# A small network moved, in two batches, beside attention and filter work

## The chip, the cores and the metric

The kernel runs on one core of one Trainium2 chip. The time is the device time of one execution in microseconds (us); smaller is better. Three runs of the kernel before took 446.56, 446.59 and 446.8 us, median 446.59.

## The reference

The input x is 8 images of 128 channels on a 32x32 grid, in float32. Two blocks follow each other.

The first is attention, per image: group norm over 16 groups, then q, k, v and output projections of 128x128, and

```
att = softmax(einsum('bci,bcj->bij', q, k) * c**-0.5, axis=2)
x1  = x + conv1x1(einsum('bcj,bij->bci', v, att), wp, bp)
```

The second is a filter in the frequency domain whose 7x7 kernel depends on the image:

```
xf = fftshift(fft2(x1)); mag = abs(xf).mean(channels)
params = relu(centre7x7(mag) @ w1 + b1) @ w2 + b2      # 3 numbers an image
k = anisotropic gaussian(params), divided by its sum    # 49 taps an image
filt = conv2d(real and imaginary part, k, zero padding)
out = ifft2(ifftshift(wr @ filt)).real + x1
```

So nothing of the filter of an image can be finished before that image's 49 taps are known, and the taps come from its own magnitudes.

## The kernel before, in words

TensorE multiplies in a float32 form with a high and a low part, so each product is three (`passes`). Attention is software-pipelined (`attention`): iteration b does the scores of image b in 8 tiles of 128 queries, and the value products, output projection, residual and frequency features of image p = b-1. In a tile t TensorE makes scores(t), VectorE the row maximum (`row_max`, L1075), ScalarE `exp` (L823), VectorE the reciprocal of the sum (L1080), POOL the scaling (`scale`, L1434), TensorE the transposes of tile t-2 (L467), ScalarE and VectorE their high and low parts (`et_hi`, L832, `et_lo`, L1090). The order on each engine is written out by hand; an engine runs its list in order, and semaphores hold it back.

`features`/`analysis` (L521) turn x1 of an image into a row block R: sums for the border and, in `FR`, the real and imaginary parts of the 25 independent frequencies near the centre.

Iteration B has no image of its own (`cur` false): it is the tail with the second half of image 7's value products, its output projection and its features. After it comes the network for all 8 images at once, one dependent piece after another, over four engines: squares (L1233, L1235), square root on ScalarE (L934, its table load at L888, the load back to Exp at L938), channel mean, hidden layer, parameters (TensorE), then `mlp_kernel`, some 30 dependent VectorE instructions on [49, 8] with one power on POOL in the middle (L1506), an Exp, the sum, and K3, the taps in three parts. `kernel_and_borders` multiplies K3 with the table gam: 14 products with weights of 112 columns and 49 with 49 columns, for the border correction.

Then `synthesis`: step i = 0 to 7 filters image i. A step of TensorE is z(i,0), r3(i+1), z(i,1), v3, khat (twice), vt of image i+1, mix(i,0), rt(i+2), mix(i,1). VectorE adds (`z_sum`, `result`), ScalarE and POOL split and multiply (`z_hi`, `z_lo`, `k_x1`, `khat_copy`). Steps 1 to 4 are a hardware loop, the others are written out. Tables for synthesis (syn, gam) are fetched by POOL's DMA queue in the tail and after it, into buffers of attention (`carve`); SP's queue writes the output of each image when its step is done.

Of the kernel before, what the change touches and what calls it, by code (L numbers as in the profile page):

```python
# [35 lines left out]
N = SIDE * SIDE  # L36
# [64 lines left out]
GAM = 2 * NZ * CH  # L101

# [12 lines left out]
def shape_tables():  # L115
# [74 lines left out]
    for i, (a, b) in enumerate(taps):  # L190
        for third in (0, K_MID, K_LO):
# [12 lines left out]
    return {"anah": ana_hi, "anal": ana_lo, "synh": syn_hi,  # L204
            "synl": np.ascontiguousarray(syn_lo[:, 0:T_COS]), "gam": gam_hi,
# [3 lines left out]
def attention_filter_kernel(nc, x, norm_w, norm_b, wq, bq, wk, bk, wv, bv, wp, bp, w1, b1, w2, b2,  # L209
                            wr, xt, anah, anal, synh, synl, gam, misc, out):  # L210
# [3 lines left out]
    with ExitStack() as ctx:  # L214
# [23 lines left out]

        WRAW = E[:, 0:5 * P].rearrange("p (i c) -> p i c", i=5)
# [42 lines left out]
        K3_AT = 96  # L282
# [17 lines left out]
        KB = carve(P)[0]  # L300
        GAM3R, GAMR = carve(NK * NK)
        GAM3R, GAMR = GAM3R[0:K_ROWS, :], GAMR[0:K_ROWS, 0:GAM]
        KHAT, KX, ZF, GF = E[:, 0:N], E[:, N:2 * N], E[:, 2 * N:3 * N], E[:, 3 * N:3 * N + 4 * CH]
        RST = T[:, 0:4 * P]
        R3S = T[0:NK, 4 * P:5 * P]
        G3S = T[0:NK, 7 * P:8 * P]
        GC = T[0:CH, 5 * P:5 * P + B * 4 * NZ]
        G3C = E[0:NK, 3 * N + 4 * CH:3 * N + 4 * CH + B * NK]

        names = """
            d_x0 d_xs d_xt d_w d_w2 d_vec d_misc d_ana d_syn d_mlp d_gam d_out
# [6 lines left out]
            v_m2 a_mag p_c25 v_c25 p_hid v_hid p_par v_ml v_n2 g_nr a_lam v_ex a_ex p_sum v_k  # L321
            p_k3 a_k3 v_k3 g_g3z p_g v_g
            g_rst p_rt a_rth v_rtl p_r3 a_r3 v_g3s p_v3 a_v3h v_v3l v_gf a_gh v_gl p_vt a_vth v_vtl
# [11 lines left out]
        def attention(run, eng):  # L335
            run(0, True, False, True)
            with eng.Fori(1, B - 1) as b:
                run(b, True, True, True)
            run(B - 1, True, True, False)
            run(B, False, True, False)  # L340

        def synthesis(first, step, eng):
            first()
            step(0, 3)
            with eng.Fori(1, B - 3) as i:
                step(i, 3)
            for i in range(B - 3, B):
                step(i, B - 1 - i)  # L350
# [41 lines left out]
        def _(pe):  # L392
# [141 lines left out]
            def rt(n):  # L534

                pe.wait_ge(s["g_rst"], 2 * n + 2)
                if is_later(n):
# [9 lines left out]
            def r3(n, after_mix=True):  # L547

                pe.wait_ge(s["v_rtl"], n + 1)
                pe.wait_ge(s["d_syn"], 32)  # L550
                if after_mix:
                    pe.wait_ge(s["v_o"], 2 * n - 3)
                m = 0
                for c in range(2):
                    w = slice(T_PR + c * P, T_PR + (c + 1) * P)
                    d_ = slice((2 + c) * P, (3 + c) * P)
                    for a, r in passes(SYH[0:CH, w], SYL[0:CH, w], RTH[0:CH, d_], RTL[0:CH, d_]):
# [992 lines left out]
```

## Time and profile before

| | us |
|---|---|
| median of 3 runs | 446.59 |
| profiled execution | 444.7 |
| its span, first to last instruction | 442.9 |
| TensorE busy | 411.5 (93%) |
| VectorE busy | 308.1 (70%) |
| ScalarE busy | 245.8 (55%) |
| POOL busy | 224.4 (51%) |

Busy time is the time in which an engine executes an instruction. The page also cuts the span into 40 slices and gives the busy share in tenths, and below it the clock that TensorE was granted in tenths of full speed:

```profile
PE   4879999999999999999999999999996199999995
...
DVE  2769698858859884894889499587633534767755
...
PEclk9989999999999999999999999999999656989998
```

PE is TensorE, DVE is VectorE. A slice is 11 us. Slices 31 and 32 are the tail's end and the network.

### The profile page before, as it was taken

To read this page: it belongs to the slowest core of one execution; us is meant where nothing else is said; L and a number is where in the kernel's file an instruction comes from. 1 tells how busy PE (TensorE), PEld (TensorE's weight loads), DVE (VectorE), ACT (ScalarE), POOL (GpSimd) and SP (SyncE) were. 2 spreads that over 40 slices of the span, in tenths; PEclk is the share of its full clock that TensorE was granted. 3 is DMA by queue.
4 is the path that set the end of the run, shared out by engine and by line. 5 is a ranking of instruction groups with operands and counts; after the bars stand their busy time and mean duration, and the time that the engine had idled before them with its cause. 6 is when DMAs were issued, how large, how long until landed. Compare 5 with 4: busy or idle time off the path is not lost.

```text
span 442.9 us, 7023 instructions
## 1 busy us (share of the span) xinstructions
PE 411.5 (93%) x2269; PEld 343.1 (77%) x2269; DVE 308.1 (70%) x573; ACT 245.8 (55%) x444; POOL 224.4 (51%) x181
## 2 busy tenths in 40 slices
PE   4879999999999999999999999999996199999995
PEld 2458788888888888888888888888875188888884
DVE  2769698858859884894889499587633534767755
ACT  1467677655747775674677466567542114544551
POOL 0076557636725862673577167456521213765660
PEclk9989999999999999999999999999999656989998
DMA  4900520100010010001001000100053200111112
GB/s 109 371 1 2 194 100 0 49 0 0 0 47 0 0 47 0 0 0 47 0 0 47 0 0 0 49 1 0 2 185 94 45 1 1 48 47 63 79 49 95
DMA packets 6350, 19.66 MB, mean 44 GB/s; under 512 B 1664, under 2 KB 2304, under 8 KB 5856
## 3 DMA queue, kind: packets, MB, share of 16 engines
q1 hardware_dynamic: 4240, 12.53, 7.9%
q0 software_dynamic: 800, 6.29, 4.4%
q10 hardware_dynamic: 1296, 0.66, 0.5%
q8 instruction: 8, 0.13, 0.1%
q14 instruction: 6, 0.05, 0.0%
HBM read 15.28 MB, written 4.19 MB: 44 GB/s over the span
## 4 chain that ended last, share of the span: by engine, by line
PE 87%; DVE 6%; ACT 4%; POOL 1%; DMA 1%; issue 1%; POOLq 0%; ACTq 0%
PE PS L394 65%; PE PS L467 12%; PE PS L521 7%; PE PS L512 2%; DMA MISC<-in_misc 1%; PE PS L543 1%; DVE ETL L1090 1%; ACT E L823 1%; ACT ETH L832 1%; DVE NMX L1075 1%; POOL E L1434 0%; POOL ML L1506 0%; DVE XTL L1095 0%; ACT KH L817 0%; ACT QH L817 0%
## 5 line engine op out<-in xcount | busy, mean ns | idle before, releaser
L1434 POOL TENSOR_TENSOR E<-E,RI 128x1024 f32<-128x1024 f32 x64 | 124.7, 1949 | 111.1 <-DVE RI L1080 111.1
L1075 DVE TENSOR_REDUCE NMX<-PS 128x1 f32<-128x1024 f32 x64 | 77.8, 1216 | 35.0 <-PE PS L394 34.4
L823 ACT ACTIVATE E<-PS,NMX 128x1024 f32<-128x1024 f32 x64 | 71.5, 1118 | 35.9 <-DVE NMX L1075 35.7
L832 ACT ACTIVATE ETH<-PS 128x512 fp32r<-128x512 f32 x128 | 69.7, 597 | 35.8 <-PE PS L467 35.4
L1090 DVE TENSOR_TENSOR ETL<-PS,ETH 128x512 fp32r<-128x512 f32 x128 | 81.9, 681 | 8.5 <-ACT ETH L832 7.7
L467 PE MATMUL PS<-MISC,E 128*128 128x128 f32 x512 | 67.8, 275 | 3.0 <-POOL E L1434 2.1
L467 PEld LDWEIGHTS PS<-MISC,E 128*128 128x128 f32 x512 | 59.5, 142 | 13.8 <-POOL E L1434 4.7
L394 PE MATMUL PS<-ETH,VH 128*128 128x512 f32 x128 | 54.6, 427 | 0.4 <-DVE ETL L1090 0.4
L394 PE MATMUL PS<-ETH,VL 128*128 128x512 f32 x128 | 50.4, 394 | 0.0
L394 PE MATMUL PS<-ETL,VH 128*128 128x512 f32 x128 | 50.1, 391 | 0.0
L394 PE MATMUL PS<-KH,QH 128*128 128x512 f32 x128 | 41.7, 407 | 2.1 <-ACT E L823 1.2
L394 PE MATMUL PS<-KL,QH 128*128 128x512 f32 x128 | 40.3, 396 | 0.0
L394 PE MATMUL PS<-KH,QL 128*128 128x512 f32 x128 | 40.1, 395 | 0.0
L394 PE MATMUL PS<-ETH 112*112 112x128 f32 (+5 forms) x128 | 40.0, 330 | 0.0
L394 PE MATMUL PS<-ETH,ETL 112*112 112x128 f32 (+3 forms) x112 | 34.7, 309 | 0.0
L1465 POOL TENSOR_TENSOR ETL<-E,ETH 128x512 fp32r<-128x512 f32 x14 | 18.4, 1316 | 22.3 <-ACT ETH L865 22.3
L394 PE MATMUL PS<-ETL,ETH 112*112 112x128 f32 (+3 forms) x96 | 29.5, 307 | 0.0
L1459 POOL TENSOR_TENSOR E<-E,X 128x512 f32<-128x512 f32 x16 | 20.3, 1283 | 18.1 <-ACT E L860 18.1
L394 PEld LDWEIGHTS PS<-KL,QH 128*128 128x128 f32 x128 | 24.1, 190 | 5.9 <-DVE KL L1069 0.6
L394 PEld LDWEIGHTS PS<-KH,QL 128*128 128x128 f32 x128 | 24.3, 190 | 5.4
L394 PEld LDWEIGHTS PS<-ETH,VL 128*128 128x128 f32 x128 | 24.0, 188 | 5.6
L394 PEld LDWEIGHTS PS<-ETH 112*128 112x128 f32 (+3 forms) x128 | 25.1, 200 | 3.6 <-DVE ETL L1117 0.2
(187 smaller groups left out, 766.7 us busy)
## 6 DMA issues: line engine op xcount, KB each, us to landing
XTF<-in_xt SPq DMA_DIRECT2D x8, 512.0 KB, 3.3
X<-in_x SPq DMA_DIRECT2D x7, 512.0 KB, 7.6
out<-X SPq DMA_DIRECT2D x7, 512.0 KB, 2.6
ANH<-in_anah POOLq DMA_DIRECT2D x1, 1320.0 KB, 6.9
ANL<-in_anal POOLq DMA_DIRECT2D x1, 1320.0 KB, 9.3
ETH<-in_synh POOLq DMA_DIRECT2D x1, 1264.0 KB, 5.7
ETH<-in_gam POOLq DMA_DIRECT2D x1, 900.4 KB, 8.1
ETL<-in_synl POOLq DMA_DIRECT2D x1, 752.0 KB, 6.9
```

Of the source, the lines that this page charges most:

```text
L394: return pe.matmul(o, a, b_, start=start, stop=stop)
L467: ins = pe.transpose(bank(ET_BANK + k)[:, j * P:(j + 1) * P], E[:, c0:c0 + P], eye)
L512: ins = pe.transpose(bank(MISC_BANK)[:, j * P:(j + 1) * P], T[:, c0:c0 + P], eye)
L521: ins = pe.matmul(o[:, at:at + width], a, r, start=t == FIRST and n == 0, stop=t == LAST and n == 2, skip_group_check=True)
L543: ins = pe.transpose(bank(4)[0:CH, i * P:(i + 1) * P], RST[:, c * CH:(c + 1) * CH], eye)
L823: act.activation(E[:, (t % 4) * N:(t % 4 + 1) * N], s_bank(t), ACT.Exp, bias=NMX[:, t % 2:t % 2 + 1], accum_out=RS[:, t % 4:t % 4 + 1]).th ...
L832: act.activation(et[:, h, 4 * k:4 * k + 4, i * P:(i + 1) * P], bank(ET_BANK + k).rearrange("p (j n) -> p j n", j=4), ACT.Copy).then_inc(s[ ...
L1075: dve.tensor_reduce(NMX[:, t % 2:t % 2 + 1], s_bank(t), AX.X, ALU.max, negate=True)\
L1090: TT(etl[part], bank(ET_BANK + k).rearrange("p (j n) -> p j n", j=4), eth[part].bitcast(F32), ALU.subtract).then_inc(s["v_lo"], 1)
L1434: TT(e, e, RI[:, t % 4:t % 4 + 1].broadcast_to([P, N]), ALU.mult)\
L1459: TT(KX[:, d_], KHAT[:, d_], X[:, bass.ds(n * N + h * HALF, HALF)], ALU.mult)\
L1465: TT(ZL[:, d_], ZF[:, d_], ZH[:, d_].bitcast(F32), ALU.subtract)\
```

## The change

The network is made in two batches, images 0 to 5 (batch 0) and 6 and 7 (batch 1), and cut into pieces that are put between other work:

- Batch 0 in iteration 7, the attention of the last image: squares and square root at its head, `centre`, `hidden`, `parameters` on TensorE in tiles 0 and 1, VectorE's chain in five parts ahead of `row_max` in tiles 3 to 7, the power on POOL behind `scale` of tile 4, sum and thirds around `analysis(6)`, the borders in the tail.
- Batch 1 in steps 0 to 4: `centre` in step 0, hidden layer, parameters, parts 1 and 2 in step 1, parts 3 to 5 in step 2 (POOL's power between z_lo(2,0) and z_lo(2,1)), sum and thirds in step 3, borders in step 4.
- The tail is a list of its own (`tail`), and it holds the work of `first` (rt, r3, v3, khat, vt of image 0) and z(0,0). Iteration B and the `cur` cases are gone.
- All steps are written out; no loop is left in `synthesis`.
- Buffers are laid by phase (`over`): the syn and gam tables, staging and results of the synthesis share memory with buffers of attention that are free earlier, and the cosine table shares XTF. Four DMAs on POOL fetch them: cos in tile 6 of image 7, gam after the last scale, near and far parts of syn after it.
- G3S is copied by ScalarE (`g3_copy`) and no longer by VectorE (L1132 before).
- ScalarE loads the tables Sqrt and Exp once a batch.

The core of the diff:

```diff
+BATCHES = ((0, B - 2), (B - 2, B))
-    with eng.Fori(1, B - 3) as i:
-        step(i, 3)
+def synthesis(tail, step):
+    tail(B - 1)
+    for i in range(B):
+        step(i, min(3, B - 1 - i))
...
 # TensorE, iteration 7 (not nxt)
+if not nxt and t == 0:
+    centre(0, bank(MISC_BANK))          # waits a_mag
+if not nxt:                             # t == 1
+    hidden(0, ...); values(p, 0, 3); parameters(0, ...)
...
+    kernel_sum(0, bank(0))              # then analysis(p)
+    kernel_thirds(0, bank(0))
...
 # TensorE
+def tail(p):
+    values(p, 0, 2); transposes(p, 7)
+    border_one(0, bank(LAST_U_BANK))    # waits v_k3, d_gam
+    values(p, 0, 3); rt(0); values(p, 1, 0); out_project(p, 0)
+    values(p, 1, 1); border_two(0, ...); x1_transposes(p, 0)
+    values(p, 1, 2); r3(0); khat(0, 0); values(p, 1, 3)
+    v3(0); khat(0, 1); features (first half); out_project(p, 1)
+    vt(0); x1_transposes(p, 1); rt(1); z(0, 0)
+    features (second half)
+def step(i, more):
+    if i > 0: z(i, 0)
+    r3(i + 1); z(i, 1)
+    if i in (1, 3, 4): pe.wait_ge(s["v_o"], 2 * i)
+    if i == 1: hidden(1)
+    if i == 3: kernel_sum(1)
+    if i == 4: border_one(1); border_two(1)
+    v3(i + 1); khat(i + 1, 0); khat(i + 1, 1)
+    if i == 0: centre(1)
+    if i == 1: parameters(1)
+    if i == 3: kernel_thirds(1)
+    vt(i + 1); mix(i, 0); rt(i + 2); mix(i, 1)
...
 # VectorE, iteration 7, at the head of tile t
+if t == 2: params(0, mb)
+if t == 3: kernel_chain(0, 1)
+if t == 4: kernel_chain(0, 2)
+if t == 5: kernel_chain(0, 3)           # waits g_nr, POOL's power
+if t == 6: kernel_chain(0, 4)
+if t == 7: kernel_chain(0, 5)
...
 # VectorE, step
+    z_sum(i, 0); g_lo(i + 1)
+    if i == 2: kernel_chain(1, 3)
+    z_sum(i, 1); v3_lo(i + 1)
+    if i == 1: params(1, o)
+    g_full(i + 2)
+    if i == 1: kernel_chain(1, 1)
+    if i == 2: kernel_chain(1, 4)
+    vt_lo(i + 1)
+    if i == 1: kernel_chain(1, 2)
+    if i == 2: kernel_chain(1, 5)
+    result(i, 0); rt_lo(i + 2); result(i, 1)
...
 # ScalarE
+def magnitudes(g):                      # head of iteration 7; step 0 after r3_copy(1)
+    act.wait_ge(s["v_m2"], 2 * g + 2)
+    act.activation(FR[:, b0:b1, NF:2 * NF], FR[:, b0:b1, 0:NF], ACT.Sqrt)
+    act.activation(UNUSED[:], ONE[:], ACT.Exp)
...
 # POOL
+scale(b, t)
+if not nxt and t == 4: angle_root(0)
+if not nxt and t == 6: pool.dma_start(COS[:], cos)
+def tail(p):
+    pool.wait_ge(s["p_s"], TILES * B)
+    pool.dma_start(GAMT[...], gam); rst(0)
+    pool.dma_start(SY[:, 0:S_U], syn[:, 0:S_U])
+    pool.dma_start(SY[:, S_U:S_END], syn[:, S_U:S_END])
+    pool.memset(G3S, 0.0); keep_x1(p, 0); rst(1); k_x1(0, 0); k_x1(0, 1); keep_x1(p, 1); rst(2)
```

## Rows read from the trace of the kernel before

**Rows 1.** Windows of TensorE's hole: stretch, length, busy by engine, clock, DMA share, GB/s
```profile
321.20:369.30 48.10, 33.27 (x212) 27.84 (x210) 18.43 (x62) 12.57 (x25) 7.90 (x13) 0.75 0.26 75
343.00:355.00 12.00, 2.37 (x30) 1.91 (x30) 6.43 (x41) 2.46 (x6) 2.32 (x3) 0.60 0.21 45
```

**Rows 2.** Timeline of TensorE: start, length, instruction, idle before it
```profile
299.90 0.71 PE L394 MATMUL PS<-KH,QH 128*128 128x512 f32 x2
...
303.77 0.48 PE L394 MATMUL PS<-KH,QH 128*128 128x512 f32 x1
...
317.28 0.45 PE L521 MATMUL PS<-ANH,XTH 128*128 128x386 f32 x1 [0.34 <-DVE XTL L1095]
...
321.18 0.40 PE L394 MATMUL PS<-ETH,VH 128*128 128x512 f32 x1
...
369.28 0.79 PE L394 MATMUL PS<-ETH 112*128 112x512 f32 x1
...
379.55 0.40 PE L394 MATMUL PS<-ETH 112*128 112x512 f32 x1
```

**Rows 3.** Chain of waits: start, length, what
```profile
281.39 3.80 PE PS L521 x24
...
290.19 2.74 PE PS L394 x12
...
397.70 8.12 PE PS L394 x50
```

**Rows 4.** Groups by line, TensorE, 355 to 363
```profile
L394 PE MATMUL PS<-K,ETH 96*49 96x8 f32 x49 | 4.2, 224 | 0.0
L394 PE MATMUL PS<-K,ETL 96*112 96x16 f32 x14 | 2.8, 335 | 0.5 <-DVE K L1117 0.5
```

**Rows 5.** Timeline of POOL, the last scale
```profile
316.29 1.90 POOL L1434 TENSOR_TENSOR E<-E,RI 128x1024 f32<-128x1024 f32 x1 [1.57 <-DVE RI L1080]
```

**Rows 6.** DMA issues: KB each, median us to landing
```profile
ANH<-in_anah POOLq DMA_DIRECT2D x1, 1320.0 KB, 6.9
...
ETH<-in_gam POOLq DMA_DIRECT2D x1, 900.4 KB, 8.1
```

**Rows 7.** Groups by line, VectorE, image 7 (286 to 318)
```profile
L1090 DVE TENSOR_TENSOR ETL<-PS,ETH 128x512 fp32r<-128x512 f32 x16 | 10.2, 680 | 0.0
L1075 DVE TENSOR_REDUCE NMX<-PS 128x1 f32<-128x1024 f32 x8 | 9.7, 1217 | 7.0 <-PE PS L394 7.0
```

**Rows 8.** Timeline of VectorE, kernel chain: first, beside pow, last
```profile
345.84 0.17 DVE L1272 SCALAR_TENSOR_TENSOR ML<-ML 49x16 f32<-49x16 f32 x1
...
347.77 0.41 DVE L1296 TENSOR_SCALAR ML<-ML 49x8 f32<-49x8 f32 x1
...
352.52 0.16 DVE L1333 TENSOR_TENSOR ML<-ML 49x8 f32<-49x8 f32 x1
```

**Rows 9.** Groups by line, POOL
```profile
L1415 POOL TENSOR_TENSOR GD<-GS,MINUS_HALF 128x1 f32<-128x1 f32 x8 | 4.4, 555 | 18.0 <-DVE GS L1004 18.0
...
L1506 POOL TENSOR_TENSOR ML<-ML,PLUS_HALF 49x8 f32<-49x8 f32 x1 | 1.7, 1676 | 8.5 <-DVE ML L1290 8.5
```

**Rows 10.** VectorE and POOL in SBUF at once: one line's durations, then timelines
```profile
L1132 DVE COPY T<-E x8: 197/1279/1284, 363.0 to 420.6; 49x98 f32<-49x98 f32 x4, 49x98 f32 x4
...
375.73 0.63 DVE L1124 TENSOR_TENSOR E<-T,MISC 112x448 f32<-112x448 f32 x1
376.27 1.28 DVE L1132 COPY T<-E 49x98 f32<-49x98 f32 x1
...
L1465 POOL TENSOR_TENSOR ETL<-E,ETH x14: 1270/1277/1374, 374.1 to 429.0; 128x512 fp32r<-128x512 f32 x14
...
376.12 1.37 POOL L1465 TENSOR_TENSOR ETL<-E,ETH 128x512 fp32r<-128x512 f32 x1 [0.76 <-ACT ETH L865]
```

**Rows 11.** Timeline of ScalarE, a table load and the next
```profile
343.47 1.28 ACT L938 ACT_TABLE_LOAD   x1
344.76 0.20 ACT L938 ACTIVATE UNUSED<-ONE 128x1 f32<-128x1 f32 x1
```

**Rows 12.** Windows: clock in two stretches
```profile
386.50:389.90 3.40, 3.40 (x11) 2.73 (x10) 2.09 (x4) 1.44 (x3) 2.70 (x4) 0.51 0.00 0
358.40:372.80 14.40, 13.79 (x83) 11.88 (x82) 5.48 (x12) 3.90 (x8) 3.19 (x4) 0.50 0.00 0
```

More of the change, by code:

```diff
@@ L339, in attention, with batch_of @@
             run(B - 1, True, True, False)
[L340 to L346, printed above, removed]
[L347 to L350 removed]
+        def synthesis(tail, step):
+            tail(B - 1)
+            for i in range(B):
+                step(i, min(3, B - 1 - i))
+        def batch_of(n):
+            return 0 if n < BATCHES[0][1] else 1
         def xt_half(k):
@@ L760, in step @@
+                if i == 1:
+                    hidden(1, small)
+                if i == 3:
+                    kernel_sum(1, small)
+                if i == 4:
+                    border_one(1, small)
+                    border_two(1, small)
                 if more:
@@ L767, in step @@
                     rt(i + 2)
+                if i == 0:
+                    pe.wait_ge(s["v_c25"], 2)
+                if i == 1:
+                    pe.wait_ge(s["v_par"], 2)
+                if i == 3:
+                    pe.wait_ge(s["v_k3"], 2)
+                if i == 4:
+                    pe.wait_ge(s["v_g3"], 2)
                 mix(i, 1, last=more == 0)
-            synthesis(first, step, pe)
+            synthesis(tail, step)
         @block.scalar
@@ L954, in first @@
                 khat_copy(0, 1)
                 k_hi(1)
+                g3_copy(1)
+                vt_hi(0)
+                misc_hi(XTH[:, 4:8, :], "p_xt", 2 * p + 2, "a_xh")
                 rt_hi(1)
+                g_hi(1)
+                z_hi(0, 0)
+                features_copy(p, LAST_U_BANK)
+            small = bank(MIX_BANK[1])
             def step(i, more):
+                if more and i > 0:
+                    g_hi(i + 1)
                 if more:
-                    g_hi(i + 1)
@@ L961, in step @@
                     r3_copy(i + 1)
-                z_hi(i, 0)
+                if i > 0:
+                    z_hi(i, 0)
+                else:
+                    magnitudes(1)
                 if more:
@@ L965, in step @@
                 z_hi(i, 1)
+                if more > 1 and i != 4:
+                    g3_copy(i + 2)
                 if more:
@@ L974, in step @@
                     rt_hi(i + 2)
-            synthesis(first, step, act)
+                if i == 1:
+                    lam(1)
+                if i == 2:
+                    kernel_exp(1)
+            synthesis(tail, step)
         @block.vector
@@ L1207, in image @@
                     if prev and t == 5:
-                        if not cur:
-                            rt_lo(0)
-                        out_lo(p, 1, pv)
+                        out_lo(p, 1)
                     if nxt and t == 6:
@@ L1368, in first @@
                 g_full(0)
+                rt_lo(0)
+                residual(p, 0)
                 g_lo(0)
-                g3_columns()
-                g3_copy(0)
+                g3_columns(0, u)
+                misc_lo(XTL[:, 0:4, :], XTH[:, 0:4, :], "a_xh", 2 * p + 1, "v_xl")
+                g_full(1)
+                out_lo(p, 1, LAST_PV_BANK)
                 v3_lo(0)
-                g_full(1)
-                g3_copy(1)
+                residual(p, 1)
                 vt_lo(0)
+                misc_lo(XTL[:, 4:8, :], XTH[:, 4:8, :], "a_xh", 2 * p + 2, "v_xl")
@@ L1397, in step @@
                 result(i, 1)
-            synthesis(first, step, dve)
+            synthesis(tail, step)
         @block.gpsimd
@@ L1522, in step @@
                     rst(i + 3)
-            synthesis(first, step, pool)
+            synthesis(tail, step)
 _ORDER = ["x", "L0_conv_norm_w", "L0_conv_norm_b", "L0_conv_wq", "L0_conv_bq", "L0_conv_wk",
```

823 lines of the change are left out of this document (487 added, 336 removed).

## The prediction

> **What bounds the kernel now.** I read the slices first: TensorE busy to about 320 us, a dip, then busy again. The windows give the dip its size [rows 1]: from 321.2 to 369.3 TensorE is busy 33.3 of 48.1 us at a mean clock of 0.75, and of 343 to 355 it works 2.4 us. The start times of TensorE [rows 2] set the ends: the analysis of image 6 starts at 317.28, the tail's first value product at 321.18, step 0's first z product at 369.28, step 1's at 379.55. So tail, network and step 0 take 58.4 us. The chain of waits [rows 3] prices full-clock work: 24 analysis products 3.80, 12 products of 512 columns 2.74 (0.23 each), one whole step 8.12 + 0.44 for the four transposes. Outside the hole TensorE is the bound, with nothing to spare, and any wait there costs its full length.
>
> **1. The hole closes: -23.1.** The network no longer stands between tail and step 0. New TensorE work from the first value product to step 1's z at full clock: 36 value products 8.2, 8 E transposes 0.9, 6 projections 1.4, 8 x1 transposes 0.9, analysis 3.8, one whole step 8.6, the first step's own rt, r3, v3, khat, vt 4.2 (half a step), centre 0.15. The borders of batch 0: 14 weights of 112 columns and 49 of 49 columns took 2.8 and 4.2 us at half clock [rows 4]; by weight size, at full clock, 1.4 + 2.1 = 3.5 (bounds 3.5 and 7.0). Sum 31.6. Waits left: border_one needs the gam table, whose DMA stands on POOL behind the last scale, which ended at 318.2 [rows 5], 3.0 ahead of TensorE's first value product. Landing 6.9 (1320 KB) to 8.6 (gam before, both parts, 8.1 from the second issue) [rows 6] later, it is there 3.9 to 5.6 after that product, while TensorE wants it at 2.3: 1.6 to 3.3 idle, I take 2.0. z(0,0) waits 0.55 for the VTH/VTL pair behind vt(0); v3_hi(1) stands behind ScalarE's two table loads in step 0: 1.15. 31.6 + 2.0 + 0.55 + 1.15 = 35.3; 58.4 - 35.3 = 23.1. The rest of the tail (out_hi, out_lo, residual, x1, XTH, XTL) is late by nothing, since features, v3, khat, vt lie between. The near and far tables land behind gam, about 8 us after the first product, wanted at 15 and 24.
>
> **2. Image 7, by VectorE: +14.2.** VectorE's loop per tile there is row_max 1.22, et_lo 1.28 (second of a pair overlapped), an exp wait 0.15 and the reciprocal 0.1 [rows 7]: 2.75. The chain parts are put in front of row_max, and TensorE's next transposes wait for et_lo. The chain ran from 345.84 to 352.68 [rows 8], less 1.9 of pow wait with 0.45 of work beside it: 5.4, by parts 1.1, 1.2, 1.5, 1.1, 0.7 with 0.8 for params. Tiles 1 to 7 with out_lo, residual and misc_lo (0.70 to 0.75 each): 3.65, 3.55, 4.6, 4.8, 8.3, 4.7, 4.1 = 33.7. TensorE's pace there was about 4 a tile (scores(4) at 299.90, scores(5) at 303.77 [rows 2]), so VectorE sets it. Tile 5 is long because part 3 waits for pow, which POOL runs behind scale(4): 1.90 + pow. Pow took 1.676 for 8 columns and 0.555 for one [rows 9], so 1.36 for six: 3.3 of waiting. Queued behind that wait on VectorE are part 3, row_max(5), et_lo(3) and out_lo(1), and for them wait exp(5), TensorE's transposes(4) and its second projection. From 290.6 the 33.7 end at 324.3, 7.0 behind 317.28.
> On top comes the port. A VectorE copy 49x98 in SBUF takes 0.20 alone and 1.28 when POOL's two-input op is running: it started at 376.27, POOL at 376.12, and both end at 377.5 [rows 10]. And POOL's own op was 1.37, against a median 1.277, where VectorE's two-input op (375.73, 0.63) was there first. Each chain part follows the reciprocal that releases a 1.90 scale, so its first op runs and the next waits: 1.35 (params), 1.75, 1.85, nothing in part 3 (pow is waited for anyway), 1.1, 1.1 (out_lo or residual pass first) = 7.2. Against it: a tensor_scalar 49x8 beside the running pow took 0.41, not 1.6 [rows 8]. Bounds 0 and 7.2; I take 7.2, since scale streams for its whole length as the op at 376.12 does. 7.0 + 7.2 = 14.2.
> The Trainium skill ("SBUF — State Buffer", Who interferes with whom) says that a VectorE op with two SBUF inputs contends with POOL ops reading SBUF, and that the one that comes second blocks fully. No row shows a small two-input op coming second; by that rule the term is 7.2, and without it 0.
> ScalarE's Sqrt and Exp loads stand ahead of exp(7,0): 1.28, and the next op starts 0.01 after its end [rows 11]. If the first load runs under the wait, nothing is late, else 0.8; I take 0. The Trainium skill ("ScalarE: Activation LUTs", What ACT_TABLE_LOAD costs) adds a drain of 1.38 to each load; the trace has none, and with two of them the time would be 2.8 longer.
>
> **3. Small TensorE pieces in images 6 and 7: +0.5** (12 one-column products are in the start at 290.6; sum, thirds 0.5).
>
> **4. Steps.** Step 1: relu wait 0.3, r3 behind rt_lo 0.4, and VectorE's params copy, g_full and part 1 meet z_lo(1,1) and the two k_x1 (1.3 each), of which vt_lo's slack of about 0.7 hides some: +2.8 (0.7 without the port). Step 2: POOL's pow stands behind z_lo(2,0): z_sum to 3.15 after the step's start, z_hi 0.65, z_lo 1.3, pow 0.72, part 3 1.5, z_sum(2,1), v3_lo: vt's second half at 8.4, not 5.3: 3.1; backlog of step 1 0.8, part 4 beside z_lo(2,1) 0.7: +4.6. Step 3: waits for the norm 0.6. Step 4: borders of batch 1, a second 3.5. The g3 copy moved to ScalarE takes 1.28 off VectorE, which is not the bound in plain steps: 0. Unrolled steps: nothing in the last steps before, which were unrolled too; 0. SP's output DMAs move with their steps.
>
> **5. Clock: +3.0.** From 386.5 to 389.9 the clock was 0.51, after 3 us of 128-column products (v3, khat, vt) and dense work since; from 358.4 to 372.8 it stayed 0.50 though TensorE was busy 13.8 of 14.4 us with small products [rows 12]. A half-rate stretch of 3.4 us costs 1.7. Before there are two in the steps. After, step 2 (idle) and step 4 (6.5 us of small products) get theirs surely, step 4 perhaps two, steps 0, 1, 3 each perhaps: some 6.1 against 3.1. Bounds 0 and +8.
>
> **Sum.** -23.1 + 14.2 + 0.5 + 2.8 + 4.6 + 0.6 + 3.5 + 3.0 = +6.1. The profiled execution took 444.7 (span 442.9 and 1.8 around it), so 450.8; the median 446.59 is 1.9 above it: 452.7 us.
>
> **Rivals.**
> A, not slower: small VectorE ops slip in between POOL's reads, as the 0.41 beside pow says; the 1.28 copy speaks against. Then 7.0 for image 7, 0.7 and 3.1 for steps 1 and 2, clock 4.1 (TensorE is the bound again, so half clock costs more): -23.1 + 7.0 + 0.5 + 0.7 + 3.1 + 0.6 + 3.5 + 4.1 = -3.6: 443.0. The blocks counted are 7.2 + 2.1 + 1.5 = 10.8, and between forecast and rival the time moves by 9.7 with them: it decides once they come to under 4.0.
> B, as A, and the clock falls in step 4 alone (2.6 against 3.1 before, -0.5 instead of +4.1, so -8.2): 438.4. For it: four of six plain steps keep full clock. Against: the waits are longer than any in the steps now.
> C, the clock stays half from step 0 to 3 as it did from 358.4 to 372.8: five more stretches of 1.7, 461. For it: that stretch. Against: dense z products raised it at 372.8.
> Each batch of the network stays in the path in another form (pow gate, borders twice) in all cases; that it doesn't leave the hole at all I exclude, since the tail waits for v_k3 alone, made in image 7.
>
> **Chances.** Forecast 0.53, A 0.32, B 0.08, C 0.07. The forecast's own range is 447 to 458. Two in ten left out: 438 to 458. What this kernel can tell from no change is 0.2%, 0.9 us. A lies to 0.8 on the faster side: faster 0.34, same 0.08, slower 0.58.
>
> **What would show it.** Right: two-input ML ops of 1 to 2 us beside scale in image 7; row_max(5) some 5 us behind the reciprocal of tile 4; the first tail product near 336; a TensorE idle of 2 us ahead of the 112-column weights; a wait of 3 us in step 2's vt; 6.5 us of small products in step 4 and half clock after. Wrong: ML ops of 0.16 to 0.25 throughout (A), TensorE unbroken in image 7, or a tail longer than 35.3 from its first product to step 1.

## The result: slower, by more than was forecast

The changed kernel takes 459.72 us (median of 10 runs, 455.6 to 461.65) against 446.33 for the kernel before (10 runs, 441.02 to 446.8). The ratio is 1.0318, with a 95% interval of 1.0269 to 1.0367. The forecast was 452.7, range 438 to 458: the sign is right, the size is not. The profiled execution took 460.13 with a span of 458.1, so the span grew by 15.2 where the sum said 6.1. Of all runs below, one of fill_waits (467.21), one of combo1 (449.25) and one of the kernel before (447.6) fell into a second, slower state, and the ratios leave them out.

Stages are named by the work of TensorE that opens them: "analysis(6)" is the first product of the analysis of image 6, "z(i,0)" the first product of step i. A plain step takes 8.55 us.

The page after, slices of TensorE and of its granted clock (40 slices of 11.5 us, tenths):

```profile
PE   4879999999999999999999999968689998999995
PEclk9999999999999999999999999997987999577699
```

The hole in TensorE is gone, as meant: between the first and the last slices the lowest is a 6, where one stood at 1 before. (The 6s of slices 27 and 29 are image 7, where TensorE waits for VectorE.) In its place the clock line has 5, 7, 7, 6 in the steps (slices 35 to 38), and a 7 each in image 7 and in the tail (28 and 31). The timeline of TensorE gives the borders of the stages. It has to be held against [rows 2], and the lines stand in the same order: analysis of image 6, first value product of the tail, border_one, step 0, steps 1 to 5, with batch 1's borders in step 4.

```profile
333.09 0.48 PE L532 MATMUL PS<-ANH,XTH 128*128 128x386 f32 x1 [0.51 <-DVE XTL L1233]
...
339.05 0.50 PE L405 MATMUL PS<-ETH,VH 128*128 128x512 f32 x1
...
343.17 1.99 PE L405 MATMUL PS<-K,GAMT 96*112 96x12 f32 x12 [1.59 <-DMA GAMT<-in_gam]
...
366.52 0.74 PE L405 MATMUL PS<-SY,VTH 112*128 112x512 f32 x2 [0.39 <-DVE VTL L1255]
...
378.13 0.63 PE L405 MATMUL PS<-SY,VTH 112*128 112x512 f32 x2
...
389.11 0.73 PE L405 MATMUL PS<-SY,VTH 112*128 112x512 f32 x2 [1.56 <-DVE VTL L1255]
...
404.01 1.05 PE L405 MATMUL PS<-SY,VTH 112*128 112x512 f32 x2
...
415.41 0.63 PE L405 MATMUL PS<-SY,VTH 112*128 112x512 f32 x2
...
418.89 3.98 PE L405 MATMUL PS<-K,GAMT 96*112 96x4 f32 x63
...
431.73 0.92 PE L405 MATMUL PS<-SY,VTH 112*128 112x512 f32 x2
```

| stage (TensorE) | before | after | change | forecast |
|---|---|---|---|---|
| start of analysis(6) | 317.28 | 333.09 | +15.8 | +14.2 |
| from there to the first tail product | 3.90 | 5.96 | +2.1 | +0.5 |
| first tail product to z(1,0) | 58.4 | 39.1 | -19.3 | -23.1 |
| z(1,0) to z(5,0), four steps | 35.8 | 53.6 | +17.8 | +14.5 |
| z(5,0) to the end | 27.6 | 26.4 | -1.2 | 0 |
| span | 442.9 | 458.1 | +15.2 | +6.1 |

The miss of 9.1 is 1.6 + 1.6 + 3.8 + 3.3 - 1.2: no single stage holds it. What the second, third and fourth share is seen in the windows (columns as in [rows 1]: length, busy by engine, granted clock):

```profile
333.00:337.00 4.00, 3.91 (x15) 3.91 (x16) 1.64 (x6) 0.28 (x1) 1.43 (x2) 0.57 0.54 127
344.00:350.00 6.00, 6.00 (x22) 5.11 (x22) 1.41 (x4) 1.45 (x3) 0.00 (x0) 0.50 0.65 245
391.00:404.50 13.50, 13.35 (x47) 11.13 (x48) 10.53 (x29) 4.90 (x12) 6.48 (x7) 0.51 0.10 40
411.90:415.40 3.50, 3.50 (x11) 2.84 (x11) 1.69 (x3) 1.53 (x3) 2.55 (x4) 0.52 0.00 0
422.80:432.40 9.60, 9.60 (x33) 7.89 (x33) 3.89 (x9) 3.83 (x9) 4.66 (x5) 0.50 0.00 0
```

TensorE ran at its lower level (1.2 GHz) in part of the analysis, for six us of the tail, nearly all of step 2, 3.5 us of step 3 and half of step 4, and was busy almost without a gap in each (13.35 of 13.5 us in step 2). The busy column shows nothing of this; only the clock column does. Below, this is called half clock.

Image 7 is where VectorE sets the pace. Its timeline, lines of the chain, and POOL's below it, with the scales beside which they ran:

```profile
295.07 1.58 DVE L1342 TENSOR_SCALAR ML<-ML 49x6 f32<-49x6 f32 x1
299.13 0.14 DVE L1357 SCALAR_TENSOR_TENSOR ML<-ML 49x12 f32<-49x12 f32 x1
299.31 1.90 DVE L1360 TENSOR_TENSOR ML<-ML 49x6 f32<-49x6 f32 x1
...
305.36 1.90 DVE L1374 TENSOR_TENSOR ML<-ML 49x12 f32<-49x12 f32 x1
...
307.80 1.23 DVE L1379 TENSOR_SCALAR ML<-ML 49x6 f32<-49x6 f32 x1
...
315.76 0.16 DVE L1385 TENSOR_TENSOR ML<-ML 49x6 f32<-49x6 f32 x1 [3.25 <-POOL ML L1677]
...
299.30 1.90 POOL L1645 TENSOR_TENSOR E<-E,RI 128x1024 f32<-128x1024 f32 x1 [2.66 <-DVE RI L1218]
305.34 1.90 POOL L1645 TENSOR_TENSOR E<-E,RI 128x1024 f32<-128x1024 f32 x1 [4.15 <-DVE RI L1218]
307.75 1.26 POOL L1637 TENSOR_TENSOR VL<-XTF,VH 128x512 fp32r<-128x512 f32 x1
```

The first op of a part (L1357) still runs in 0.14. The second lasts to the very end of POOL's scale: 299.31 + 1.90 and 299.30 + 1.90. L1379 does the same beside POOL's value_lo. The wait of 3.25 for the square root was forecast as 3.3.

### The profile page after: what moved, and what is told of

It is laid out like the page before. It is cut to its first block, busy times and chain, and to the rows that moved or that the text cites. A ratio compares the mean times of both kernels' runs of the same rounds, so it can differ in the third digit from the quotient of the medians.

```text
span 458.1 us, 7117 instructions
## 1 busy us (share of the span) xinstructions
PE 428.3 (93%) x2346; PEld 353.5 (77%) x2346; DVE 321.3 (70%) x613; ACT 249.3 (54%) x458; POOL 226.0 (49%) x182
## 4 chain that ended last, share of the span: by engine, by line
PE 78%; DVE 9%; ACT 4%; DMA 3%; POOL 3%; issue 2%; ACTq 0%; POOLq 0%
PE PS L405 60%; PE PS L478 10%; PE PS L532 6%; DVE NMX L1213 2%; DMA GAMT<-in_gam 2%; ACT E L912 2%; POOL E L1645 2%; PE PS L523 1%; DVE ETL L1228 1%; PE PS L554 1%; DMA MISC<-in_misc 1%; DVE ML L1360 1%; POOL VL L1637 1%; DVE ML L1342 0%; DVE T L1249 0%
## 5 line engine op out<-in xcount | busy, mean ns | idle before, releaser
L405 PE MATMUL PS<-ETH,VH 128*128 128x512 f32 x128 | 56.0, 438 | 0.0
L405 PE MATMUL PS<-ETH,VL 128*128 128x512 f32 x128 | 51.4, 402 | 0.0
L405 PE MATMUL PS<-ETL,VH 128*128 128x512 f32 x128 | 51.4, 401 | 0.0
L1684 POOL TENSOR_TENSOR ZL<-ZF,ZH 128x512 fp32r<-128x512 f32 x14 | 18.6, 1325 | 37.6 <-ACT ZH L963 37.6
L405 PEld LDWEIGHTS PS<-ETH,VH 128*128 128x128 f32 x128 | 25.0, 195 | 4.1
L405 PEld LDWEIGHTS PS<-KH,QH 128*128 128x128 f32 x128 | 22.6, 191 | 6.7 <-ACT E L912 1.6
L405 PEld LDWEIGHTS PS<-ETL,VH 128*128 128x128 f32 x128 | 25.0, 195 | 3.5
L1637 POOL TENSOR_TENSOR VL<-XTF,VH 128x512 fp32r<-128x512 f32 x16 | 20.6, 1286 | 13.8 <-ACT VH L890 13.8
L405 PE MATMUL PS<-SY,VTH 112*128 112x256 f32 (+1 forms) x96 | 24.5, 346 | 2.1 <-DVE VTL L1255 1.9
```

What stands on the lines that cost most here:

```text
L405: return pe.matmul(o, a, b_, start=start, stop=stop)
L1637: TT(VL[:, 4 * k:4 * k + 4, :], xt_half(k), VH[:, 4 * k:4 * k + 4, :].bitcast(F32), ALU.subtract).then_inc(s["g_vl"], 1)
L1684: TT(ZL[:, d_], ZF[:, d_], ZH[:, d_].bitcast(F32), ALU.subtract)\
```

## Experiments

TensorE's stage starts in the profiled execution of each kernel, beside which the single experiments are read:

| kernel | median us | analysis(6) | z(0,0) | z(1,0) | z(5,0) | span |
|---|---|---|---|---|---|---|
| before | 446.33 | 317.3 | 369.3 | 379.6 | 415.3 | 442.9 |
| after | 459.72 | 333.1 | 366.5 | 378.1 | 431.7 | 458.1 |
| after_again | 459.76 | 331.8 | 365.0 | 378.8 | 432.2 | 458.3 |
| port_after | 453.11 | 325.5 | 358.7 | 370.4 | 424.0 | 451.8 |
| pow_first | 458.66 | 331.0 | 364.0 | 377.6 | 430.1 | 456.6 |
| vt_first | 458.36 | 332.8 | 363.1 | 374.7 | 428.1 | 454.3 |
| fill_waits | 462.85 | 333.0 | 366.6 | 378.3 | 431.5 | 458.0 |
| fill_sized | 458.87 | 332.8 | 366.2 | 377.8 | 431.1 | 457.8 |
| no_batch1 | 437.34 | 332.3 | 364.0 | 374.9 | 409.0 | 435.1 |
| no_border1 | 450.15 | 332.4 | 364.2 | 378.0 | 422.1 | 448.2 |
| combo1 | 445.07 | 321.1 | 350.4 | 362.0 | 417.3 | 443.3 |
| combo2 | 441.37 | 321.4 | 349.3 | 363.1 | 413.1 | 439.2 |
| combo3 | 439.63 | 321.7 | 351.7 | 363.3 | 411.7 | 437.8 |

### The port: port_after

The port theory is the second half of the prediction's part 2: a small VectorE op that starts while POOL runs an op that reads SBUF is held until that op ends. The chain of small ops is moved to where POOL is mostly idle.

```diff
-                    (in front of row_max) params(0), kernel_chain(0, 1..5)
+                    (in front of row_max) kernel_chain(0, 3)
                     row_max(b, t)
                     et_lo(b, t - 2)
+                    params(0), kernel_chain(0, 1), (0, 2), (0, 4), (0, 5)
```

> The changed kernel with parts 1, 2, 4, 5 of batch 0's chain and the params copy put behind et_lo in image 7, instead of in front of row_max; part 3 stays in front. VectorE does the same work; only what POOL runs beside it differs (scale starts at the reciprocal and lasts 1.90, row_max and et_lo take 2.5). Theory port: in the changed kernel the small VectorE ops of these parts took 0.5 to 1.9 us instead of 0.15 to 0.25, some 7 to 8.5 us more in all; they fall back to 0.15 to 0.25, and the first tail value product comes 6 to 8 us earlier: 452 to 454 us. Rival (the order of waits, not the port, makes image 7 long): the ops stay long or the tail's start moves by under 2 us: 458 to 460.

453.11 us (4 runs, 452.17 to 454.69), ratio to before 1.0175 (1.0112 to 1.0238). Two of the same lines of VectorE, at their new place, and the POOL scale between them (L1374 takes 0.17 there):

```profile
302.14 0.16 DVE L1360 TENSOR_TENSOR ML<-ML 49x6 f32<-49x6 f32 x1
...
311.18 0.16 DVE L1385 TENSOR_TENSOR ML<-ML 49x6 f32<-49x6 f32 x1 [3.25 <-POOL ML L1671]
...
303.27 1.90 POOL L1639 TENSOR_TENSOR E<-E,RI 128x1024 f32<-128x1024 f32 x1 [4.05 <-DVE RI L1218]
```

The chain's ops between 290 and 332, added up in the timeline, come to 6.5 us, and to 15.8 in the changed kernel: 9.3 of blocking is gone, and the analysis starts 7.6 earlier. Only the place of the ops was changed, so the port theory holds, and rival A falls. The move changed the order of VectorE's work too (row_max and et_lo no longer wait for the chain); no run parts the two, but in combo1 below the chain's own work still costs its full 3.8 us at the new place, so the order alone gave little. This is the rule of the Trainium skill ("SBUF — State Buffer", Who interferes with whom), that a VectorE op with two SBUF inputs and a POOL op reading SBUF exclude each other and that the one that comes second blocks fully. The trace agrees: 1.90 for an op of 49 x 6 that takes 0.16 alone.

### Which small ops are blocked: probe_kinds

```diff
+                    if t in (1, 3, 5, 7): three ops of 49x6 in front of row_max
+                        t == 1: tensor_tensor(SBUF, SBUF)    t == 3: tensor_scalar(SBUF)
+                        t == 5: tensor_tensor(PSUM, SBUF)    t == 7: tensor_scalar(PSUM)
```

> The kernel before, with three small VectorE ops of 49 x 6 (all mutually independent) put in front of row_max in tiles 1, 3, 5, 7 of every image: tile 1 two SBUF inputs, tile 3 one SBUF input (tensor_scalar), tile 5 one PSUM and one SBUF input, tile 7 one PSUM input. POOL's scale of 1.90 us runs beside them. Theory port: of those with two SBUF inputs, one per tile comes second and takes up to 1.9 us; those with a PSUM operand stay at 0.15 to 0.25; the one-input op is open: in the changed kernel one took 1.58 and 1.23, another beside pow 0.4. Rival (every small op beside POOL is slow, whatever it reads): 1 us or more in tiles 5 and 7 too.

Groups by line of VectorE (24 ops each, three per image):

```profile
L1088 DVE TENSOR_SCALAR SCR<-MISC 49x6 f32<-49x6 f32 x24 | 11.2, 519 | 0.6 <-PE PS L395 0.6
L1086 DVE TENSOR_TENSOR SCR<-MISC 49x6 f32<-49x6 f32 x24 | 4.2, 223 | 0.0
L1093 DVE TENSOR_SCALAR SCR<-PS 49x6 f32<-49x6 f32 x24 | 2.3, 147 | 0.5 <-PE PS L395 0.5
L1090 DVE TENSOR_TENSOR SCR<-PS,MISC 49x6 f32<-49x6 f32 x24 | 2.3, 147 | 0.4 <-PE PS L395 0.4
```

With an operand in PSUM an op of either kind keeps 0.147. These ran in the middle of a scale in all eight images. A tensor_scalar with its one input in SBUF does not: 0.519 on average, since in each of the eight images one of the three was held to the end of the scale. In the image at 147.59 they took 1.39 together and ended at 148.98, behind a scale of 146.91 to 148.80. The prediction had left this form open. The ops with two SBUF inputs ran free in seven images: at 22.70 POOL was idle, and in the others they had started 0.14 to 0.16 ahead of the scale (at 139.76, the scale at 139.91). In the eighth one of them was held to the scale's end, for 1.879. VectorE's three ops, and POOL's scale:

```profile
56.87 2.04 DVE L1086 TENSOR_TENSOR SCR<-MISC 49x6 f32<-49x6 f32 x3
...
57.00 1.89 POOL L1454 TENSOR_TENSOR E<-E,RI 128x1024 f32<-128x1024 f32 x1 [4.83 <-DVE RI L1098]
```

The rival "every small op beside POOL is slow" is out. The 96 ops lengthened the span from 442.9 to 456.6.

### The square root: pow_first

```diff
+                    if not nxt and t == 4: angle_root(0)
                     scale(b, t)
-                    if not nxt and t == 4: angle_root(0)
```

and the same ahead of z_lo(2,0) for batch 1.

> The changed kernel with POOL's square root put ahead of scale(4) in image 7 and ahead of z_lo(2,0) in step 2. Theory: part 3 on VectorE waited 3.25 us for it in image 7, since it stood behind a scale of 1.90; now it is done before row_max(5), so image 7 gets 3 us shorter, and scale(4) 1.4 later with slack: 456.5 us. In step 2 nothing changes, since TensorE did not stand still there (14.9 us at half clock, idle 0.37). Rival (VectorE is not what sets image 7's length): within 0.5 of 459.7. A third: the 3.25 us of waiting covered port blocks of part 3, which now starts beside scale(4) and is blocked for up to 1.9: 458.

458.66 us (457.98 to 460.96), and the analysis starts 2.1 earlier, not 3. That is the third expectation. Part 3 starts without waiting, and its second op runs into scale(4), which was over by then before:

```profile
311.77 0.15 DVE L1385 TENSOR_TENSOR ML<-ML 49x6 f32<-49x6 f32 x1
311.96 1.83 DVE L1387 TENSOR_TENSOR ML<-ML 49x6 f32<-49x6 f32 x1
...
311.88 1.90 POOL L1645 TENSOR_TENSOR E<-E,RI 128x1024 f32<-128x1024 f32 x1 [2.24 <-DVE RI L1218]
```

The wait had covered a port block, so the two gains are worth more together than apart.

### The standstill ahead of step 2: vt_first, fill_waits, fill_sized

```diff
 vt_first:    step 1 of VectorE
-                kernel_chain(1, 1)
                 vt_lo(2)
+                kernel_chain(1, 1)
                 kernel_chain(1, 2)
 fill_waits:  TensorE, ahead of border_one's wait for gam and ahead of z(2,0)
+                for _ in range(6): matmul(bank, avg, MISC[:, 0:512])
 fill_sized:  the same with range(2)
```

> The changed kernel with part 1 of batch 1's chain put behind vt_lo(2) in step 1. In the changed kernel TensorE stood still for 1.56 us ahead of step 2 (387.55 to 389.11), waiting for VTL, and from 391.1 to 404.5 its clock was half: step 2 took 14.9 us against 8.55. Theory idle: the standstill brings the half clock; both go, 1.5 + 5 to 6.3 us: 452 to 453 us. Rival mix: the clock falls by the small products of steps 0 and 1 whatever the wait: only 1.5 us goes: 458.2. Third: the wait was covered by nothing else and returns at part 2 beside result(1,0): 459.7.

458.36 us (456.24 to 459.57), nearest to the rival mix's 458.2, but the 1.5 us of that rival did not go. The standstill of 1.56 us is not gone: it moved to r3(3) of step 2, where VectorE's rt_lo(3) now stands behind two parts of the chain. TensorE's timeline:

```profile
387.32 0.38 PE L405 MATMUL PS<-RTH,SY 112*128 112x128 f32 x1 [1.82 <-DVE RTL L1255]
```

Step 1 fell to 9.3 and step 2 rose to 16.4: the wait came back, as the third expectation has it. The run says nothing on what causes the half clock. The profiled execution is the fastest of the four, with a span 3.8 below that of the changed kernel; 3.2 of it came from a tail that kept its clock (30.3 us from the analysis to z(0,0) instead of 33.4), in which no code was changed.

> The changed kernel with six unused products of 512 columns (1.4 us) ahead of border_one's wait for the gam table in the tail, and six ahead of z(2,0)'s wait for VTL at the start of step 2, where TensorE stood still for 1.59 and 1.56 us. Theory idle: the half clock that follows (343.4 to 350 in the tail, 391.1 to 404.5 in step 2) comes from the standstill: border_one's 14 products fall from 2.63 to 1.5, the tail gets 2 to 3 us shorter, step 2 falls from 14.9 to 10 to 12 us (the pow wait and blocked parts show up then): 452 to 456 us. Rival small: the clock goes by the narrow products of the step, filled or not: 459 to 460.5.

462.85 us (459.93 to 467.21), outside both expectations. The profiled execution is the fastest, and its span, 458.0, is that of the changed kernel. The six products took 4.75 and 5.3 us instead of the 1.4 that I had counted: products of 512 columns from these f32 operands cost 0.8 to 0.9 each. They overshot both waits by over 3 us. The windows of fill_waits, to be read against the second and third line of those of after:

```profile
344.00:350.00 6.00, 6.00 (x33) 4.19 (x32) 0.48 (x2) 0.50 (x1) 0.00 (x0) 1.00 0.65 245
389.00:405.00 16.00, 13.94 (x63) 9.86 (x61) 11.00 (x32) 4.23 (x10) 6.44 (x7) 0.89 0.09 34
```

The clock was higher: 1.00 instead of 0.50, and 0.89 instead of 0.57 for the same 389 to 405. That the products brought this is not shown: no_border1 below, without any and with the same code up to step 3, has 1.00 from 344 to 350 too and 0.79 from 389 to 405. What the trace does price is the half clock. From border_one to z(0,0) it is 20.5 us instead of 23.4: a half-clock stretch of 6 us costs 2.8. In step 2, in contrast, less came back. Where TensorE stood in it, by its timeline, and VectorE's wait for POOL's square root there:

```profile
399.99 0.31 PE L405 MATMUL PS<-RTH,GH 112*112 112x128 f32 x1 [2.06 <-DVE V L1262]
...
397.76 0.15 DVE L1392 TENSOR_TENSOR ML<-ML 49x2 f32<-49x2 f32 x1 [2.26 <-POOL ML L1684]
```

Steps 2 and 3 took 13.2 + 9.8 instead of 14.9 + 11.4. The 13.4 us at half clock had lost 6.6 us of work, and 3.3 returned: the other half was the wait for the square root and for v3_lo, which the slow TensorE had hidden.

> The changed kernel with two unused products instead of the six of fill_waits at both places: there they took 4.75 and 5.3 us for waits of 1.59 and 1.56 (0.8 to 0.9 us each), TensorE stood 3 us longer than needed at both, and yet 344 to 350 had clock 1.00 instead of 0.50, and 389 to 405 0.89 instead of 0.57. Theory idle: two fill the waits without lengthening them; the tail gets 2.5 to 3 shorter; step 2 goes from 14.9 to 12 to 13 (waits for pow and V take the place), step 3 from 11.4 to 10: 452 to 455 us. Rival: the longer filling (over 4 us at full width), not the closed gap, kept the clock: 459.

458.87 us (455.74 to 459.94), the rival's number, and by the two ranges not to be told from the changed kernel. This one missed in the tail: the analysis ran at full clock there, TensorE came earlier to the same wait, did its two products (1.88) and still stood for 1.34. From 344 to 350 the clock was 0.50. A filling that ends before the transfer lands proves nothing, so the tail stays open between the closed gap, the longer filling and chance. Ahead of step 2 the pair delayed z(2,0) by 0.7, and the clock from 389 to 405 was 0.79; steps 2 and 3 came to 25.0 instead of 26.3. Both lie within what executions without any filling show: 0.79, and 23.6 for the two steps, in no_border1.

### What the second batch costs: no_batch1, no_border1

```diff
 no_batch1:   every operation of batch 1's network and borders left out
 no_border1:  border_one(1), border_two(1), g_columns(1), g3_columns(1) left out
```

> The changed kernel without the network and borders of batch 1 (images 6 and 7 use the columns of images 0 and 1), so this work is left out on every engine; the steps are otherwise the same. It prices the second batch. In the changed kernel steps 1 to 4 took 10.98, 14.90, 11.40 and 16.32 us against 8.55 of a plain one, 19.4 too much. Theory: small products and waits of batch 1 bring also the half clock; all but the 1.7 to 3.1 that the kernel before has in its steps too goes: 442 to 444 us. Rival: the half clock is the steps' own in this phase (v3, khat, vt), and only waits and the 63 border products go, 7 to 8 us: 452. By the prediction's own terms (2.8 + 4.6 + 0.6 + 3.5 + 3.0) it would be 445.2.

437.34 us (436.94 to 439.3), ratio to before 0.9814 (0.9773 to 0.9855): 5 us below the theory's range. From z(1,0) to z(5,0) it is 34.2 us, exactly four plain steps, at full clock:

```profile
374.90:409.00 34.10, 34.10 (x217) 29.30 (x216) 21.57 (x37) 18.69 (x45) 23.04 (x25) 1.00 0.16 63
```

So the 19.4 us above that in the changed kernel go with batch 1, half clock included, and in this execution no half clock is the steps' own (the kernel before has some, [rows 12]). The rival falls. The whole fell by 22.4, 3 more than the steps: 1.7 of it lies in the tail (31.7 us instead of 33.4), where nothing was left out, and 0.7 in step 0.

> The changed kernel without border_one and border_two of batch 1 and their two copies in step 4 (images 6 and 7 use the border columns of images 0 and 1); the rest of batch 1's network stays. In step 4 the 63 products took 3.98 us and z(5,0) came at half clock until 432.3. Theory: the products themselves 3.9, and the half clock behind them 3.9 more: 452 us. Rival: the clock falls in step 4 without them: 455.8.

450.15 us (448.94 to 453.32), 1.9 below the theory's 452. Steps 1 to 4 took 12.0, 14.1, 9.5 and 8.5 us. In step 4 the borders thus cost 7.8: 3.98 for the 63 products and 3.8 for the half clock behind them. Step 3, in which nothing was left out, took 9.5 instead of 11.4, which accounts for the 1.9. The other 9.9 above plain steps are the rest of the network, in steps 1 and 2 above all.

### The same kernel again: after_again

> The changed kernel, unaltered, profiled a second time. In port_after, pow_first, vt_first, no_batch1 and no_border1 the code of the tail is the same, yet from the analysis of image 6 to z(0,0) it took 33.2, 32.9, 30.3, 31.7 and 31.8 us, and 33.4 in the changed kernel, with TensorE waiting 0.7 to 2.9 for the gam table in all of them. Theory drift: which stretches fall to half clock differs from execution to execution, so the tail comes out anywhere from 30 to 33.5 and the whole time within 455.6 to 461.7, with mean clock and span going together. Rival fixed: the same program gives the same stretches: tail 33.4, span 458, half clock from 343.4 to 350 and from 391 to 404.5 again.

459.76 us (454.99 to 460.67), span 458.3 with the same mean clock, 0.952. Between the two profiled executions the stretches moved and the sum did not. Two windows of its tail, two of its steps, and TensorE's wait in step 2:

```profile
344.00:350.00 6.00, 6.00 (x24) 4.76 (x23) 3.08 (x5) 1.96 (x4) 0.39 (x1) 0.79 0.16 61
350.00:357.00 7.00, 7.00 (x69) 6.37 (x68) 1.96 (x4) 1.28 (x4) 1.19 (x3) 0.76 0.01 2
387.50:391.00 3.50, 3.43 (x11) 2.30 (x10) 3.24 (x13) 1.28 (x4) 2.12 (x4) 0.52 0.00 0
391.00:398.50 7.50, 5.22 (x34) 4.31 (x32) 5.05 (x16) 1.48 (x4) 1.96 (x2) 0.95 0.18 72
...
398.53 0.45 PE L405 MATMUL PS<-RTH,GH 112*112 112x128 f32 x1 [2.15 <-DVE V L1255]
```

Border_one ran at full clock this time, 1.51 for its 14 products, after a longer wait (2.90 instead of 1.59), and by the lengths of the value products (0.63 instead of 0.40) the half clock lay from 343.0 to 346.4 and from 353.3 to 356.4, not in one piece; from border_one to z(0,0) it is 23.3 again. Ahead of step 2 there is no standstill this time: TensorE was at half clock from 387.5 to 391 while busy. Then the clock was up for most of step 2, and there the forecast's wait shows: the second half of vt starts 8.15 after the step's start, where the prediction said 8.4.

The theory of drift holds, and the fixed one falls. The sum drifts too, if one takes all executions of the kernel: on the whole the time goes with the mean clock, from 454.99 us at 0.970 to 461.65 at 0.948. In vt_first border_one to z(0,0) took 20.2 us with the same code in the tail and a wait of 1.60, against 23.4 and 1.59 in the changed kernel, so the standstill alone does not decide it. What does, no run here settles.

### Mended versions: combo1, combo2, combo3

```diff
 combo1:  all of batch 0's chain behind et_lo; the square root ahead of scale(4)
          and of z_lo(2,0)
          tail, TensorE:  - transposes(7), border_one, values(0,3), rt(0)
                          + transposes(7), values(0,3), rt(0), border_one
          tail, VectorE:  g_columns behind out_lo(0) and rt_lo(0)
 combo2:  combo1, and batch 1: parts 1, 2 behind result(1,1), parts 3, 4 behind
          result(2,1), part 5 behind g_lo(4); kernel_sum behind vt(4), thirds
          ahead of z(4,1), border_two behind khat(5)
 combo3:  combo2 with part 5 behind part 4
```

> The changed kernel with all of batch 0's chain behind et_lo, POOL's square root ahead of scale(4) (and of z_lo(2,0)), and in the tail border_one behind values(0,3) and rt(0), with g_columns behind out_lo and rt_lo. From the runs so far: 7.6 of port blocks, 2.6 of the pow wait, which stays where part 3 is in front (TensorE stood still for 3.2 at its transposes in port_after), 1.6 to 2.9 of the gam wait: 446.5 to 448.5 us. Rival: image 7 is then bound by TensorE and POOL earlier than that (33.5 us for 8 tiles before), so of the pow wait only 1 us comes back: 450.

445.07 us (10 runs, 442.0 to 449.25), ratio 0.9975 (0.9929 to 1.002): no difference from before, and 1.4 below the range expected. The analysis starts at 321.1, 12.0 earlier than in the changed kernel; port and square root apart gave 7.6 and 2.1, so together they give 2.3 more than their sum, the block of 1.83 in pow_first for the most part. What is left against before is 3.8, and the prediction's figure for the chain's own work without blocks and square root was 7.0 - 3.3 = 3.7. The wait for gam is 0.17, and 29.3 us lead from the analysis to z(0,0) instead of 33.4. TensorE's timeline:

```profile
330.52 1.51 PE L405 MATMUL PS<-K,GAMT 96*112 96x12 f32 x14 [0.17 <-DMA GAMT<-in_gam]
```

> combo1 with batch 1's network laid anew in the steps: parts 1 and 2 behind result(1,1), parts 3 and 4 behind result(2,1) (POOL is idle there until z_lo), part 5 behind g_lo(4) in step 3; kernel_sum behind vt(4), the thirds in step 4 ahead of z(4,1), border_one behind z(4,1), border_two behind khat(5). In combo1 steps 1 to 4 took 10.8, 12.3, 15.5 and 16.6 us against 8.55. Theory (waits and port blocks in steps 1 and 2, then the half clock behind the standstill, are what the second batch costs beside its products): steps 1 to 3 come to 8.6 to 9.5, step 4 to 12 to 14 (its 63 narrow products stay): 432 to 437 us. Rival (the half clock of steps 2 to 4 comes whatever the waits, from narrow products): step 3 stays above 12, step 4 at 16: 441 to 444.

441.37 us (6 runs, 439.96 to 442.46), ratio 0.9894 (0.986 to 0.9927): 1.1% faster than the kernel before, at the rival's time. Step 2 took 9.0, as the theory has it, and step 1 10.1; steps 3 and 4 took 13.7 and 17.3, which speaks for the rival: the last op of part 5 was held for 1.15 beside z_lo(3,0), TensorE then stood 1.62 for v3_lo, and the 49 border products came at half clock (3.98 us; 2.37 for as many in the tail of combo1).

```profile
387.37 1.15 DVE L1421 TENSOR_TENSOR ML<-ML 49x2 f32<-49x2 f32 x1
...
389.50 0.45 PE L405 MATMUL PS<-RTH,GH 112*112 112x128 f32 x1 [1.62 <-DVE V L1256]
...
402.26 3.98 PE L405 MATMUL PS<-K,GAMT 96*49 96x2 f32 x49
```

> combo2 with part 5 of batch 1's chain behind part 4 at the end of step 2 instead of in front of z_sum(3,1). In combo2 its last op took 1.15 us beside z_lo(3,0), v3_lo came late and TensorE stood for 1.62 us in step 3, which took 13.7 us with half clock from 389.5. Theory: no op of the chain is beside POOL then; the standstill falls to under 1 us and step 3 to 9 to 11: 438.5 to 440. Rival: z_sum(3,0) comes 0.75 later and the wait moves to mix(3,0), the clock falls all the same: 441.4.

439.63 us (12 runs, 438.81 to 443.87), ratio 0.9923 (0.9874 to 0.9971), the kernel before, measured beside it, at 445.87. The standstill fell to 0.76, as expected, and step 3 to 11.7, not to the 9 to 11 expected; step 4 stays at 17.3. Combo2 and combo3 can't be told apart by these intervals; both beat the two kernels.

## Why the prediction was right on the sign and wrong on the size

**The step that failed is the clock.** The port, the square root and the wait for gam came as forecast, and image 7 was missed by 1.6 us only; wrong is the price of half clock. The prediction counted the analysis and the tail "at full clock", half clock at nothing, and gave the steps +3.0, added to their waits. The runs showed 1.7 us of it in the analysis and 3.2 in the tail, and some 13 us of lost work in steps 2 to 4, partly in place of waits.

**The hole closes, -23.1, measured -19.3.** The mis-sized term is the work "at full clock". Up to border_one the sum was right: 4.3 us from the first product were forecast, 4.12 measured, with a wait for gam of 1.59 (forecast 2.0). That is in part luck: the slow analysis put the last scale 5.1 us ahead of the first product and not 3.0, and the gam table landed 9.2 us behind it and not 6.9 to 8.6. From border_one to z(1,0) 31.0 were forecast and 35.0 came. Vt_first, whose execution happened to keep clock 1.00 there, took 31.8. Its window, and that of the changed kernel:

```profile
342.88:374.68 31.80, 31.13 (x224) 26.56 (x225) 13.87 (x26) 15.14 (x33) 10.40 (x14) 1.00 0.14 49
343.17:378.13 34.96, 34.29 (x223) 29.26 (x224) 13.91 (x26) 15.24 (x33) 10.39 (x14) 0.90 0.13 45
```

So 3.2 of the 4 us are half clock. The other 0.8 is work sized 1.8 too low (31.1 busy, 29.3 in the sum) less waits sized 1.0 too high. I had given the borders bounds of 3.5 and 7.0 and took the lower end, and [rows 12] already showed 14.4 us of small products at clock 0.50 while busy. The v3_hi term (1.15) did not appear: TensorE was idle for 0.3 us in the whole of step 0.

**Image 7, +14.2, measured +15.8.** Its three parts stand: chain 3.7 (3.8 in combo1), port 7.2 (7.6 by port_after), square root 3.3 (the wait measured 3.25; its removal gave 2.1 alone by pow_first and 4.4 beside port_after by combo1). What was missed is 1.6: POOL's value_lo and keep_x1 held chain ops too (1.23 for L1379, 0.71 for the first op of part 2 in port_after), and one-input ops are held like two-input ones. (The prediction's chain parts add up to 5.6, where its text says 5.4; that changes nothing here.) ScalarE's table loads made nothing late, as taken: exp(7,0) started at 289.35, released by VectorE's row maximum, and the next op followed each load by 0.02.

**Small pieces, +0.5, measured +2.1.** The 24 analysis products behind image 7 took 5.5 us against 3.80 in [rows 3], at a mean clock of 0.69 (0.57 from 333 to 337). The earlier arrival would have met the gam wait, so here it cost less than it looks.

**Steps 1 to 4, +11.5, and clock, +3.0, together 14.5; measured +17.8.** Step by step it took 2.4, 6.4, 2.9 and 7.8 above a plain step, where 2.8, 4.6, 0.6 and 3.5 were forecast for waits and products and 3.0 for the clock of all of them. Two errors of opposite sign. The clock was at half for 13.5 + 3.5 + 9.6 us in the steps, some 13 us of lost work, where the kernel before took 1.6 us more than four plain steps in all. The waits of step 2 (4.6 forecast) hardly showed, 0.37: at half clock TensorE was the slower of the two. Fill_waits shows both sides, and so does after_again with no change of code: clock up, and waits of 2.06 and 2.15 for V in its place. I had added the two as if they could not overlap. The borders in step 4 were forecast at 3.5 and took 3.98.

**Rivals.** A (small ops slip in) is excluded by port_after. C, the clock at half in five more stretches, gave 461, and the time is 460; its mechanism is the one that came, though it put the stretches in steps 0 to 3, and they came in the analysis, the tail and steps 2 to 4. It had a chance of 0.07, and the range ended below it. That its number fits so well is in part luck: it added a loss of 8.5 us and kept the waits whole; some 13 us were lost in the steps alone, and part of the waits vanished in them. The row that spoke for it was in the prediction. B fell with A.

**What can be told apart.** The prediction took 0.2%, from three runs within 0.3 us. Ten runs of the kernel before go from 441.02 to 446.8, so the intervals here are about 0.5% to either side.

**Still open:** why two executions of the same code put the half clock at different places, what in the tail of vt_first kept it up, and whether filling a wait keeps it up at all.

## What to carry to other kernels

Small VectorE ops are not small next to a POOL op that reads SBUF: put them where POOL is idle, or let them read PSUM (the probe's ops that did were not held); here moving them was worth 6.6 us, and all re-placing together turned +3% into -1%. When narrow products are moved into a stretch where TensorE is the bound, price them, and what follows them, at half clock as well, as an upper bound. A clock term and a wait term in the same step overlap and must not simply be added: in step 2 half of what the clock gave back went into waits.

## What the runs showed of the hardware that was not expected

- A tensor_scalar of 49 x 6 with its only input in SBUF is held by POOL's two-input op like a two-input one (1.58 in the changed kernel; 0.519 on average in the probe), and with its input in PSUM it is not (0.147). The Trainium skill ("SBUF — State Buffer", Who interferes with whom) lists tensor_scalar among the ops that can take the shared pair of ports when their operands allow it; the trace agrees even at six columns.
- A product of 512 columns with both operands plain f32 from MISC took 0.79 to 0.94 us (4.75, 5.31 for six, 1.88 for two; the trace has two records for each); those of the kernel's split operands take 0.23 [rows 3].
- The same program lost the same time to half clock in two executions (mean clock 0.952 in both) with the stretches at other places, and over all its executions the time goes from 454.99 (mean clock 0.970) to 461.65 (0.948). The kernel before does the same: of those measured beside combo3, some took 440.85 to 441.32 at 0.965, the others 445.74 to 447.38 at 0.953 to 0.958.
